# Query norms by products with a column of ones, placed behind the weighted contexts

## The edit

The four transposes of the squared queries into a PSUM bank, and VectorE's sum over that bank, become four products: each tile of 128 x 128 squares is the stationary operand, a column of ones is the moving one, and the result is one column of sums. VectorE only adds the epsilon, straight from PSUM. The four products stand behind the weighted context at the end of the head step on TensorE; the transposes stood ahead of it. In the experts' stage, VectorE's low part of the hidden values is put ahead of the key block transposes.

```diff
@@ VectorE, experts
                         hidden(m, n2, h)
+                        hidden_low(n2, h)
                         for u in units_at(n2 - BLOCK_LAG):
                             key_blocks(u)
-                        hidden_low(n2, h)
@@ VectorE, head step
             def query_squares(N):
-                v.wait_ge(q_sq_turned, N + 1)
-                V.tensor_reduce(qst[:], bank[2][:].rearrange("p (i d) -> p i d", d=HD), AX.X, ALU.add).then_inc(q_summed, 1)
                 v.wait_ge(q_summed, N + 1)
-                V.tensor_scalar(qss[:], qst[:], HD * EPS, None, ALU.add).then_inc(q_sum_eps, 1)
+                V.tensor_scalar(qss[:], bank[2][:, 0:HTILES], HD * EPS, None, ALU.add).then_inc(q_sum_eps, 1)
@@ TensorE, head step
                 for i in range(HTILES):
-                    ins = tr(bank[2][:, tile_cols(i)], qsq[:, tile_cols(i)], ident[:])
-                ins.then_inc(q_sq_turned, 1)
+                    ins = mm(bank[2][:, i:i + 1], qsq[:, tile_cols(i)], ones[:], start=True, stop=True)
+                ins.then_inc(q_summed, 1)
@@
                     head_output(N - 2, at in (2, HEADS + 2), at == HEADS + 1)
+                if at != 0:
+                    weighted_context(N - 1, ahead(n, h, -1)[1])
                 if at != LAST:
                     query_squares(N + 1)
-                if at != 0:
-                    weighted_context(N - 1, ahead(n, h, -1)[1])
```

More of the change, by code:

```diff
@@ L184, in flamingo @@
         wqlo = put3("wqlo", [P, KT, HD], F32R)
-        qst = put3("qst", [P, HTILES])
         qss = put3("qss", [P, HTILES])
@@ L263, in flamingo @@
         q_mm = sem("q_mm"); q_hi = sem("q_hi"); q_lo = sem("q_lo"); q_sq = sem("q_sq")
-        q_sq_turned = sem("q_sq_turned"); q_summed = sem("q_summed"); q_sum_eps = sem("q_sum_eps"); q_scaled = sem("q_scaled")
+        q_summed = sem("q_summed"); q_sum_eps = sem("q_sum_eps"); q_scaled = sem("q_scaled")
         scores_mm = sem("scores_mm"); s_max = sem("s_max"); s_bias = sem("s_bias"); s_exp = sem("s_exp")
```

## What the kernel has to compute

```python
def _L1_xattn_ref(hidden_states, encoder_hidden_states, Wq, Wk, Wv, Wo, gq, gk):
    def rmsnorm(x, g, eps=EPS):
        var = jnp.mean(jnp.square(x), axis=-1, keepdims=True)
        return x * jax.lax.rsqrt(var + eps) * g
    ...
    q = rmsnorm(q, gq)
    k = rmsnorm(k, gk)
    scores = jnp.einsum('bqhd,bkhd->bhqk', q, k) * scale
    attn = jax.nn.softmax(scores, axis=-1)
    out = jnp.einsum('bhqk,bkhd->bqhd', attn, v)
    out = out.reshape(B, Sq, H * D)
    return out @ Wo
```

## Where the time went without the edit

| | |
|---|---|
| time, median of 3 | 570.18 us (569.52 to 571.77) |
| the profiled execution, time | 573.11 us |
| its span | 571.3 us |
| TensorE products, busy | 549.4 us (96%) |
| TensorE weight loads | 458.4 us (80%) |
| VectorE | 434.8 us (76%) |
| ScalarE | 338.4 us (59%) |
| GpSimd | 337.8 us (59%) |

### Profiler output for the unedited kernel

The page is one execution under the profiler, slowest core; times in us unless marked ns, Lnnn a source line. Parts: engine busy times, 40 slices in busy tenths (PEclk is TensorE's granted clock), DMA queues, the critical chain, the costliest instruction groups (busy, mean ns, idle before and its releaser), DMA issues.

```text
span 571.3 us, 9299 instructions
## 1 busy us (share of the span) xinstructions
PE 549.4 (96%) x3013; PEld 458.4 (80%) x3013; DVE 434.8 (76%) x865; ACT 338.4 (59%) x919; POOL 337.8 (59%) x343
## 2 busy tenths in 40 slices
PE   9999999999999999997799999999999999999997
PEld 5778888888778787875688888887888888788886
DVE  3866777787678776867777788879889999964743
ACT  4878655656545654434566666666776665674332
POOL 4440767678666765504677777778788888830100
PEclk9999999999999999997899999999999999999999
DMA  7600464646456574400011111100000000000011
GB/s 251 286 1 10 115 178 130 171 153 176 141 136 195 140 185 153 140 14 11 19 56 47 48 46 47 33 21 9 20 20 21 18 20 20 10 1 1 1 38 37
DMA packets 38855, 44.55 MB, mean 78 GB/s; under 512 B 4668, under 2 KB 29948, under 8 KB 38556
## 3 DMA queue, kind: packets, MB, share of 16 engines
q1 hardware_dynamic: 38364, 44.02, 25.9%
q10 hardware_dynamic: 448, 0.01, 0.0%
HBM read 34.45 MB, written 9.57 MB: 77 GB/s over the span
## 4 chain that ended last, share of the span: by engine, by line
PE 58%; DMA 16%; DVE 12%; SPq 6%; issue 3%; ACT 3%; POOL 1%; DVEq 0%; ACTq 0%; POOLq 0%
DMA turned<-kblk 16%; PE bank L283 16%; PE bank L284 15%; PE bank L285 15%; SPq L388 6%; PE bank L1439 3%; PE bank L1413 3%; DVE smax L1075 2%; DVE qlo L1064 1%; DVE olo L1093 1%; DVE PTlo L1088 1%; PE bank L1260 1%; PE bank L1381 1%; PE bank L1286 1%; PE bank L1228 1%
## 5 line engine op out<-in xcount | busy, mean ns | idle before, releaser
L533 POOL TENSOR_TENSOR Pm<-Pm,prec 128x512 f32<-128x512 f32 x64 | 69.2, 1082 | 48.9 <-DVE nbias L1079 32.7
L757 ACT ACTIVATE Pm<-bank,nbias,qsc 128x256 f32<-128x256 f32 x128 | 71.9, 575 | 40.5 <-DVE nbias L1079 40.5
L690 ACT ACTIVATE hidhi<-hid 128x512 fp32r<-128x512 f32 x48 | 30.4, 633 | 87.4 <-DVE hid L992 85.4
L283 PE MATMUL bank<-XThi,wlo 128*128 128x512 f32 x192 | 74.8, 390 | 0.0
L284 PE MATMUL bank<-XThi,whi 128*128 128x512 f32 x192 | 74.7, 389 | 0.0
L285 PE MATMUL bank<-XTlo,whi 128*128 128x512 f32 x192 | 74.7, 389 | 0.0
L489 POOL TENSOR_TENSOR wlo<-wraw,whi 128x768 fp32r<-128x768 f32 x24 | 45.8, 1912 | 36.4 <-ACT whi L696 35.5
L988 DVE TENSOR_TENSOR act<-act,CE 128x512 f32<-128x512 f32 x48 | 50.6, 1053 | 20.6 <-ACT act L684 20.4
L996 DVE TENSOR_TENSOR hidlo<-hid,hidhi 128x512 fp32r<-128x512 f32 x48 | 48.9, 1019 | 15.2 <-ACT hidhi L690 13.0
L1075 DVE TENSOR_REDUCE smax<-bank 128x2 f32<-128x512 f32 x64 | 43.8, 685 | 12.7 <-PE bank L285 12.6
L1088 DVE TENSOR_TENSOR PTlo<-bank,PThi 128x512 fp32r<-128x512 f32 x64 | 40.9, 679 | 3.6 <-ACT PThi L762 3.6
(11 more groups left out here) (196 smaller groups left out, 1682.1 us busy)
## 6 DMA issues: line engine op xcount, KB each, us to landing
wraw<-in_moe SPq DMA_DIRECT2D x24, 384.0 KB, 7.3
turned<-kblk SPq DMA_DIRECT2D x32, 256.0 KB, 2.2
kraw<-turned SPq DMA_DIRECT2D x128, 64.0 KB, 2.0
wqraw<-in_wq SPq DMA_DIRECT2D x32, 128.0 KB, 2.1
CE<-combine SPq DMA_DIRECT2D x7, 512.0 KB
wo<-in_wo SPq DMA_DIRECT2D x1, 2048.0 KB, 13.6
wff<-in_wff SPq DMA_DIRECT2D x10, 192.0 KB, 2.5
x<-in_x SPq DMA_DIRECT2D x2, 512.0 KB, 7.3
```

Source lines behind the costliest of these rows:

```text
L283: mm(out, wl_, mhi, start=start, stop=False, skip_group_check=True)
L533: nc.gpsimd.tensor_tensor(pm, pm, prec[par][:, b, :].unsqueeze(2).broadcast_to([P, 2, SEQ]), ALU.mult).then_inc(s_norm, 1)
L757: act_(Pm[par][:, b, i, :], bank[4 + b][:, tile_cols(i, SEQ)], ACT.Exp, bias=nbias[:, b, i:i + 1], scale=qsc[par][:, 2 * b + i:2 * b + i + ...
```

## Measured

Change in run time: +5.6%.

The changed kernel takes 602.29 us (median of 4, 600.72 to 604.81) against 570.33 us before: a ratio of 1.0556, 95% interval 1.0522 to 1.059. The forecast was 579 us in a range of 571.5 to 588: the direction was right, the size was less than a third of what came.

A forecast was written before the change was run, and what follows sets the result against it. The prediction took TensorE to bound the first half of the head steps and VectorE the second. +5 us (first 15 steps), +6 (about 12 steps) and -2 (expert stage) made +9 us: 579 us, range 571.5 to 588.

The forecast's parts named there:

- The exposed wait: Plain head step: with the sums put last, about 0.45 us of TensorE stall ahead of the weighted context.
- The price of the products: Plain head step on TensorE: four products of one column load four weight tiles and take 0.3 to 0.5 us.
- The rival that forecast 564 us: Column products cost only 0.2 us and freed VectorE paces the second half without new waits; faster by over 0.5%: chance 0.11.
- The term of -0.1: Plain head step: the -0.1 us in 7.18 + 0.45 - 0.1, giving 7.5 us or a little more.
- VectorE as the limit of the second half: Second half of head steps: VectorE waits for context and squares, +0.4 to +0.8 us a step, +6 us for about 12 steps.
- The experts' line: Expert stage: the earlier low part of the hidden values removes most of TensorE's 3.8 us wait, -2 us.

## Afterwards

### Why the prediction was right in direction and wrong in size

The forecast was +9 us; the medians gave +32. Main cause: each of the 31 steps that sum squares became about 0.88 us longer, about half by the place and half by the price of the fp32 products.

The place: the squares' sums left a slot in which they were nearly free. TensorE's weighted context needs the low part of the turned probabilities, and starts 2.81 us after the transposes of the probabilities. These and the output product fill 2.3 us of that, and the transposes of the squares filled the rest: 0.36 us of work and 0.15 us of waiting. Put behind the context, the sums leave TensorE idle ahead of it (18.7 us over the kernel where it had been 0.0) and come on top. With the cheapest products tried (fp32r, the type of most products here) the place alone adds 0.44 us a step. The price: the fp32 products take 0.82 us where the fp32r ones take 0.36, and the step grows by another 0.44 us.

A kernel with only the old transposes moved behind the context took 603.3 us against 571.8. That equals the loss of the change, but not by the same sum: there VectorE's reduction, now in the way of the softmax, took the part of the dearer products. The length of a plain head step in the six kernels shows how the parts combine (fp32 and fp32r name the type of the squares and the ones):

| squares summed by | ahead of the context | behind it |
|---|---|---|
| transposes and VectorE's reduction | 7.18 us (before) | 8.16 us |
| fp32 products of one column | 7.54 us | 8.06 us (the change) |
| fp32r products of two columns | 7.18 us | 7.62 us |

**The exposed wait: right.** The prediction took about 0.45 us of stall ahead of the context in each plain step. With the output product's 1.51 us taken off, and the 0.79 us of the probabilities' transposes themselves, the 2.81 us from these to the context leave 2.81 - 0.79 - 1.51 = 0.51 us. With the cheap fp32r products the place costs 7.62 - 7.18 = 0.44 us a step. The kernel with them behind the context took 587.7 us and the one with them ahead of it 570.8; of these 17 us some 3 belong to the experts' line, which only the first of the two has.

**The price of the products: wrong, and the step that failed.** The prediction took 0.3 to 0.5 us for "four products of one column", counting four weight tiles. Against the 0.51 us slot of the transposes this made -0.1 in its sum of 7.18 + 0.45 - 0.1. The products are 8 loads and 8 products, and hold 0.82 us against the transposes' 0.36. So the step is 7.18 - 0.51 (the old slot) + 0.51 (the same slot, now idle) + 0.82 + 0.07 (slower start of the scores) = 8.07 us; 8.06 was measured. The term of -0.1 was in truth +0.38, and the step +0.88 instead of +0.35 us. With the double loads and products taken away by fp32r the kernel with the sums at the end takes 587.7 us instead of 602.3. The rival that forecast 564 us from products of 0.2 us falls by the same 0.82 us.

The Trainium skill, "FP8 and Floating Point Precision", section "TensorE Precision Notes", gives four passes for true fp32. This trace shows two load and product pairs for each fp32 product. In the profile before, an fp32 product of 256 columns held 2 x 0.226 us (5.42 us for 24 records), where an fp32r one held 0.12, so in time it is near four:

```profile
256.41 5.42 PE L1381 MATMUL bank<-wo,wv 128*128 128x256 f32 x24
```

The Trainium skill, "TensorE: Matmul & The Clock Gate", section "LDWEIGHTS (loading the stationary operand)", takes a load's time from its columns alone; for 128 columns its formula gives an estimate of 107 ns. Here a pair with one moving column took 0.82 / 8 = 0.10 us from start to start, which agrees; the profile's record of one such load is longer, 0.19 us, and overlaps the next. The trace before held a sign of this price that went unread: the 16 fp32 products of the output and value weights stand there as 32 records, while a transpose is one.

**VectorE as the limit of the second half: wrong in part.** The prediction read VectorE's 70.79 us busy in 75 as a limit, and gave +0.4 to +0.8 us a step for its waits on the context and the squares. Steps of 7.42 us grew to 8.31; the last seven grew by 0.6 to 1.15 us, 0.93 on average (7.89 to 8.82). That is much as in the first half, where TensorE's own sum explains it. The wait that was forecast is there (1.32 us for the sums in a plain step) but needs no term of its own. Taking the reduction away without lengthening the products (the fp32r products ahead of the context) left the steps of 7.42 us at 7.42, with VectorE down from 94% to 87% busy, and shortened four of the last seven by about 0.3 us. So for most of the second half VectorE's sum of busy time set nothing. What holds those steps at 7.42 instead of 7.18 us was not isolated; the timeline suggests VectorE's operation on the softmax bias, which spans 0.93 instead of 0.16 us there and ends as GpSimd's split of the feed-forward weights does, both in the kernel before and in the one with the fp32r products ahead. What VectorE is rid of counts only where it stands in a chain: behind the context, the reduction made VectorE's softmax bias wait 0.54 us for the query scale and the step 0.56 us longer, and this is why the transposes at the end (8.16 us a step) were no better than the dearer products (8.06).

**The experts' line: wrong sign.** It was booked at -2 us because TensorE waited 3.8 us for the low part. That wait fell to 0.8 us, but VectorE then stood idle 44 times for ScalarE's high part (32.3 us against 10.7), where the block transposes had filled the time; alone the line made the kernel 0.55% slower (0.28 to 0.83%), some 3 us. The experts' stage was 2.4 us longer on average in the three traces with the line than in the four without it. In the one trace of the whole change it was only 0.2 us longer, so its share of the 32 us is known to lie between 0 and 3 us and no closer.

The account: 31 steps at +0.88 us are 27.3 us, and one slow step at the start, 11.2 us where 7.1 had been, adds 3.2 us beyond its 0.88. The prediction had +11 us for 27 steps and nothing for the slow one, whose cause stays open. In the two traces the distance from the first to the last squares grew by 30.1 us (233.0 to 263.1), of which 1.6 are not felt: what lies ahead of the first squares and behind the last ones is shorter by 0.4 and 1.2 us. So the two profiled executions differ by 28.5 us (571.3 to 599.8) and the medians by 32.0. The 3.5 us between are not located in a trace; the profiled execution of the kernel before was itself 2.8 us above its median.

### What to carry to other kernels

When work is moved on a full engine, ask first which wait it was filling: the room it leaves does not close if the next product depends on another engine. Count what a product of one or two columns costs by its loads, and by the records that its type already shows in the profile; for a sum over partitions fp32 paid each load twice here (0.82 us for four products), and fp32r saved nothing over transposes (0.36 us for either four). A high busy share need not be a limit (94% here was not): look for the chain that passes through the engine, and book a removed operation only if it stands there.

### What the runs showed of the hardware

A weight load and product pair with one or two moving columns took 0.09 to 0.10 us (0.36 us for four in fp32r, 0.82 us for eight in fp32), as much as a 128-column fp32 transpose (0.36 us for four).

TensorE's clock differed at the start of the head steps. The windows of 280 to 288 us (the number behind the five busy times is the granted clock), of the kernel before:

```profile
280.00:288.00 8.00, 6.73 (x42) 6.09 (x42) 6.16 (x16) 4.45 (x12) 5.50 (x6) 0.85 0.06 16
```

and of the changed kernel:

```profile
280.00:288.00 8.00, 6.27 (x27) 5.34 (x27) 4.09 (x12) 3.90 (x11) 4.22 (x4) 0.67 0.05 16
```

In both kernels TensorE had waited for the low part of the queries just before (2.85 us up to 279.04 in the kernel before, 2.01 us up to 278.24 in the changed one). In both, the products of the scores that follow stood 0.213 us apart instead of 0.12, with a granted clock of 0.50 from 280 to 282 us, the 1.2 GHz level. The kernel before was back at full clock at 282.4 us, the changed one only at 285.1 us, after its six products of the queries had stood 0.43 us apart instead of 0.23 and the eight products of the squares had taken 1.56 instead of 0.82 us. With the fp32 products ahead of the context the same window had 0.66 and the next one 0.79, and two slow steps there cost about 3 of that kernel's 14 us; with the fp32r products ahead it had 0.90 and no slow step. A low clock there does not make a slow step by itself: with the experts' line alone the window had 0.79, and its steps lasted 7.05 and 7.18 us. What makes the difference in this short stretch was not tried.
